# Local attention on eight cores: the mask moves from VectorE to TensorE, the subtraction of the maximum from GpSimd to VectorE

## The chip, the cores and the metric

One Trainium2 chip, eight cores. Each core runs the same program on one of eight sequences, with no traffic between cores. The metric is the device time in microseconds of the slowest core.

## The reference

Two blocks with adaptive layer norms around them. Block 0 is attention and a mixture of experts, block 1 a small attention over the heads of each token ("first attention" below: it is the kernel's stage with the names a_...) and then six local layers, 16 heads of 64, windows of 32 tokens, which take two thirds of the time. Of a local layer this is what matters:

```python
def local_attention(q, k, v):          # 16 heads, windows of w = 32 queries
    bk2, bv2 = look(bk), look(bv)      # keys, values: the window before and this one, 64
    mask = (it < jb) | (it > jb + w) | (jb == -1)
    sim = jnp.einsum('bhwie,bhwje->bhwij', bq, bk2) * QK_SCALE
    sim = jnp.where(mask, -jnp.finfo(sim.dtype).max, sim)
    attn = jax.nn.softmax(sim, -1)
    out = jnp.einsum('bhwij,bhwje->bhwie', attn, bv2)
for i in range(6):
    x = attn_layer(shift_tokens(x), Wqkv[i], q_scale[i], k_scale[i], Wo[i]) + x
    x = ffn_layer(shift_tokens(x), ln_g[i], ln_b[i], W1[i], b1[i], W2[i], b2[i]) + x
```

attn_layer projects to q, k, v, normalizes q and k per head, rotates them, runs local_attention and projects back; ffn_layer is a layer norm, two matmuls, a gelu gate and a matmul.

## The kernel before

A core holds 512 tokens of 128 features. A local layer cuts them into four tiles of 128 tokens; two tiles are a pair, so six layers have 12 pairs and 24 tiles. The engines meet only through semaphores, and the order of each engine's work is a list written by hand: TENSOR_SLOT, SCALAR_SLOT, VECTOR_SLOT, POOL_SLOT (GpSimd) and SYNC_SLOT. An entry such as ("mask", 2, 1, 0) says: in slot k do step mask for pair k - 2, tile 1 of the pair, block 0. All engines walk the slots; one slot is one period of the trace. The last number of a TensorE entry is the PSUM bank (four banks of 128 x 512 f32, `la_banks`); moved[j] counts how often bank j has been read out and may be written again.

A tile's steps: project (TensorE, L1524), squares (ScalarE), rope and sums (VectorE: rotation products L1903 and L1908, sums of squares L1887 and L1890), rotate (GpSimd L1714; for the last tile's keys VectorE's rotate_last, L1915), inverse_norms (ScalarE L1769, L1771), scale (GpSimd L1724), turn (TensorE transposes, L1541), take_q and take_k (ScalarE L1784, L1795, out of PSUM), score (TensorE L1555). A tile's scores are two blocks, u = 0 and 1, of two windows each: 128 partitions are 2 windows x 2 heads x 32 queries, the 512 columns are 8 head pairs x 64 keys. "Block (1,0)" below is tile 1 of the pair, u = 0. Then, per block: mask (VectorE L1926 adds the bf16 mask, a 64-column table spread over the 8 head pairs by a stride of zero, and moves the sum from PSUM to `la_pr` in SBUF; L1930 takes the maximum of each 64), center (GpSimd L1732 subtracts it in place), exps (ScalarE L1810, two activations), totals (VectorE L1935 and a reciprocal), normalize (GpSimd L1738), turn_weights (L1563), take_weights (L1829), weigh (L1584), take_weighed (L1837), out (output projection, L1597), add_x (VectorE residual, L1944). The feed-forward of a pair runs in between: ff_center L1608, ff_mean L1614, ff_rstd (ScalarE L1850, L1852), ff_norm (VectorE L1951, and L1955, a multiply and add of 128 x 256 from SBUF to SBUF), ff_up L1621 and L1622, gelus L1863 between two table loads (L1855, L1866), ff_gate L1962, ff_down L1631, ff_add L1971.

The first attention has a score step of its own with three of the same operations: L1153 writes a bf16 mask into the bank by a matmul with the identity, L1270 takes the maximum from PSUM, and L1275 subtracts it from PSUM into SBUF.

Of the kernel before, what the change touches and what calls it, by code (L numbers as in the profile page):

```python
# [10 lines left out]
ALU = mybir.AluOpType  # L11
# [6 lines left out]
P = 128  # L18
TT = T // P
# [1338 lines left out]
class LocalLayers:  # L1358
# [75 lines left out]
    def run(self, A, result):  # L1434
# [4 lines left out]
            "scaled turned scored maxima_ready centered exp_ready totals_ready rtotals_ready weights_ready "  # L1439
# [7 lines left out]
        with ExitStack() as ctx:  # L1447
# [41 lines left out]
            with nc.Block() as block:  # L1489
                @block.tensor  # L1490
                def _(pe):
# [52 lines left out]
                    def score(n, u, _):  # L1544
# [6 lines left out]

                        for p in range(NPAIR):
                            for w in (2 * u, 2 * u + 1):
                                r, at = HALF * (w % 2), P * i + WIN * w
                                mm = pe.matmul(to[r:r + HALF, HALF * p:HALF * p + HALF], qb[:, n % 2, p, w, :],  # L1555
                                               kt[:, p, at:at + 2 * WIN], start=True, stop=True, skip_group_check=True)
# [132 lines left out]
                def _(pool):  # L1689
# [38 lines left out]
                    def center(n, u):  # L1728

                        i, count = (2 * n + u) % 4, 2 * n + u + 1  # L1730
                        pool.wait_ge(sem["maxima_ready"], count)
                        pool.tensor_tensor(pr[:, u, :, :], pr[:, u, :, :], mx[:, i, :].unsqueeze(2).broadcast_to([P, NPAIR, 2 * WIN]),  # L1732
                                           ALU.subtract).then_inc(sem["centered"], 1)

# [12 lines left out]
                    steps = dict(tables=next_tables, rotate=rotate, scale=scale, center=center, normalize=normalize)  # L1747
# [8 lines left out]
                def _(act):  # L1756
# [41 lines left out]
                    def exps(n, u):  # L1798
                        act.wait_ge(sem["centered"], 2 * n + u + 1)
# [82 lines left out]
                def _(dve):  # L1882
# [34 lines left out]
                    def mask(n, u):  # L1917

                        i, count = (2 * n + u) % 4, 2 * n + u + 1
                        j, used = place[("score", n, u)]  # L1920
                        first = 1 if (n % TT == 0 and u == 0) else 0
                        dve.wait_ge(sem["scored"], count)
                        if n:

                            dve.wait_ge(sem["exp_ready"], 2 * (n - 1) + u + 1)
                        dve.tensor_tensor(pr[:, u, :, :], mid[:, j, :].rearrange("p (a k) -> p a k", a=NPAIR),  # L1926
                                          me.mask[:, first, :].unsqueeze(1).broadcast_to([P, NPAIR, 2 * WIN]),
                                          ALU.add).then_inc(moved[j], 1)
                        dve.wait_ge(moved[j], used)
                        dve.tensor_reduce(mx[:, i, :], pr[:, u, :, :], AX_X, ALU.max).then_inc(sem["maxima_ready"], 1)  # L1930
# [48 lines left out]
                    dve.wait_ge(me.mask_loaded, 16)  # L1979
# [6 lines left out]
                    steps = dict(sums=sums, rope=rope, rotate_last=rotate_last, mask=mask, totals=totals, add_x=add_x,  # L1986
# [18 lines left out]
              "take_q take_k take_v exps take_weights take_weighed sums rope mask center totals add_x").split()  # L2005
# [23 lines left out]
    ("rope", 2, 1, 1), ("add_x", 3, 1), ("sums", 2, 1, 1), ("mask", 2, 0, 0), ("rotate_last", 2, 1), ("ff_norm", 3),  # L2029
    ("mask", 2, 0, 1), ("totals", 2, 0, 0), ("ff_gate", 3, 0), ("ff_gate", 3, 1), ("ff_gate", 3, 2), ("ff_add", 3),  # L2030
    ("mask", 2, 1, 0), ("totals", 2, 0, 1), ("mask", 2, 1, 1), ("totals", 2, 1, 0), ("rope", 1, 0, 0), ("sums", 1, 0, 0),
# [3 lines left out]
    ("scale", 3, 1, 1), ("center", 3, 0, 1), ("tables", 2), ("normalize", 3, 0, 0), ("center", 3, 1, 0),  # L2035
    ("normalize", 3, 0, 1), ("center", 3, 1, 1), ("normalize", 3, 1, 0), ("rotate", 2, 0, 0), ("normalize", 3, 1, 1),
# [93 lines left out]
```

## Time and profile before

| | us |
|---|---|
| median of 3 runs | 769.81 |
| the runs | 769.41, 769.81, 777.26 |
| span of the profiled execution, core 2 (slowest) | 767.4 |
| spans of the other cores in it | 757.7 to 765.4 |
| busy of the span: TensorE 652.0, VectorE 528.7, ScalarE 465.7, GpSimd 348.5 | |

The profiled execution is one execution on the chip, and its own time is the span of core 2, from its first to its last instruction; the device time of a run lies a little above such a span (769.81 against 767.4 us). All rows below are of core 2. Times in them are microseconds from the start of the span. Ends of matmuls are modelled, so of a row of matmuls the start of the next one is the surer number.

### The profile page before, as it was taken

The page shows a single profiled execution, that of the slowest core. Times are in us where ns is not written, and L with a number is a line of the kernel's source. Part 1 is how long each engine was busy: PE and PEld are TensorE (multiplying, and loading weights), DVE is VectorE, ACT ScalarE, POOL GpSimd, SP SyncE. Part 2 cuts the span into 40 slices and gives each one's busy share as a digit, 9 for nine tenths or more (in the row PEclk, how much of TensorE's full clock was granted, in tenths as well). Part 3 has the DMA queues.
Part 4 walks back from the last instruction along what each step waited for, and adds up shares of the span by engine and source line. Part 5 has one row for each costly group of instructions (what it writes and reads, how often), then busy time and mean ns, then how long its engine had stood idle before and what let it go on. Part 6 is the DMA issues. An engine that isn't in the chain of part 4 may idle for free.

```text
span 767.4 us, 14624 instructions; the slowest of 8 cores (757.7 to 767.4 us)
## 1 busy us (share of the span) xinstructions
PE 652.0 (85%) x5622; PEld 428.8 (56%) x5622; DVE 528.7 (69%) x840; ACT 465.7 (61%) x823; POOL 348.5 (45%) x233
## 2 busy tenths in 40 slices
PE   5159997899798479898989898989898989999885
PEld 3112222444377157676766766666676767677673
DVE  2557641610364888888887879787979697979733
ACT  3004575535331348786959596968777778777772
POOL 4100000011110578666765676677757675757630
PEclk9655799899999879999999999999999999999996
DMA  4520007461000001040103310331015010401010
GB/s 123 109 67 1 2 5 223 127 196 45 0 1 1 1 0 43 1 129 2 42 2 77 108 43 1 77 107 44 1 22 162 2 43 1 98 1 43 1 43 14
DMA packets 31301, 38.52 MB, mean 50 GB/s; under 512 B 12699, under 2 KB 23713, under 8 KB 30321
## 3 DMA queue, kind: packets, MB, share of 16 engines
q1 hardware_dynamic: 29577, 35.12, 16.4%
q10 hardware_dynamic: 792, 1.84, 1.2%
q0 software_dynamic: 864, 0.63, 0.7%
q8 instruction: 45, 0.74, 0.4%
q14 instruction: 23, 0.19, 0.1%
HBM read 27.35 MB, written 1.05 MB: 37 GB/s over the span
## 4 chain that ended last, share of the span: by engine, by line
DVE 20%; issue 16%; PE 16%; ACT 13%; POOL 3%; ACTq 0%; DVEq 0%; POOLq 0%
DVE la_ss L1887 5%; PE la_banks L1555 5%; PE la_banks L1597 4%; DVE la_t L1908 4%; DVE la_ss L1890 4%; ACT la_qb L1784 3%; DVE la_sum L1935 3%; ACT la_pn L1810 2%; ACT L1855 2%; POOL la_pr L1732 2%; ACT la_kt L1795 2%; PE la_banks L1541 2%; ACT la_sq L1762 1%; ACT la_ff_gate L1863 1%; DVE la_pr L1926 1%
## 5 line engine op out<-in xcount | busy, mean ns | idle before, releaser
L1714 POOL TENSOR_TENSOR la_t<-la_t 128x1024 f32<-128x1024 f32 x36 | 84.9, 2359 | 47.8 <-DVE la_t L1908 45.4
L1524 PE MATMUL la_wide_banks<-la_wqkv,xa 128*128 128x512 f32 x192 | 93.0, 609 | 7.7 <-POOL la_vn L1751 5.8
L1732 POOL TENSOR_TENSOR la_pr<-la_pr,la_max 128x512 f32<-128x512 f32 x48 | 60.9, 1268 | 85.2 <-DVE la_max L1930 85.2
L1724 POOL TENSOR_TENSOR la_qkn<-la_t,la_rn 128x1024 f32<-128x1024 f32 x48 | 91.8, 1912 | 10.8 <-POOL la_t L1714 8.3
L1738 POOL TENSOR_TENSOR la_pn<-la_pn,la_rsum 128x768 f32<-128x768 f32 x48 | 70.5, 1469 | 23.6 <-DVE la_rsum L1937 22.0
L1541 PE MATMUL la_banks<-square,la_qkn 128*128 128x128 f32 x384 | 55.4, 284 | 27.2 <-ACT la_qb L1784 24.1
L1541 PEld LDWEIGHTS la_banks<-square,la_qkn 128*128 128x128 f32 x384 | 44.0, 143 | 41.3 <-ACT la_qb L1784 27.1
L1597 PE MATMUL la_banks<-la_os,la_wo 128*128 128x128 f32 x384 | 59.9, 321 | 7.2 <-ACT la_os L1837 5.9
L1810 ACT ACTIVATE la_pn<-la_pr 64x512 f32<-64x512 f32 x96 | 60.3, 628 | 4.8 <-POOL la_pr L1732 3.6
L1597 PEld LDWEIGHTS la_banks<-la_os,la_wo 128*128 128x128 f32 x384 | 55.7, 231 | 12.5 <-ACT la_os L1837 12.5
L1829 ACT ACTIVATE la_pt<-la_banks 96x512 f32<-96x512 f32 (+1 forms) x96 | 53.0, 592 | 15.6 <-PE la_banks L1563 15.5
L1903 DVE TENSOR_TENSOR la_t<-la_wide_banks,la_cs 128x1024 f32<-128x1024 f32 x48 | 58.1, 1210 | 5.3 <-ACT la_sq L1762 5.0
L625 DVE TENSOR_REDUCE a_max<-a_ring 128x1 f32<-128x512 f32 x64 | 40.6, 686 | 30.3 <-PE a_ring L487 30.3
L1908 DVE TENSOR_TENSOR la_t<-la_wide_banks,la_cs 128x512 f32<-128x512 f32 x96 | 61.4, 681 | 0.0
L1555 PE MATMUL la_banks<-la_kt,la_qb 128*64 128x64 f32 x1536 | 54.4, 229 | 7.3 <-ACT la_kt L1795 7.3
L1555 PEld LDWEIGHTS la_banks<-la_kt,la_qb 128*64 128x64 f32 x1536 | 49.9, 142 | 17.3 <-ACT la_kt L1795 12.3
L1784 ACT ACTIVATE la_qb<-la_banks 64x512 f32<-64x512 f32 x96 | 56.5, 589 | 3.9 <-PE la_banks L1541 3.0
L1887 DVE TENSOR_REDUCE la_ss<-la_sq 128x16 f32<-128x1024 f32 x48 | 58.3, 1214 | 0.7
L1935 DVE TENSOR_REDUCE la_sum<-la_pn 128x8 f32<-128x768 f32 x48 | 45.5, 947 | 18.6 <-ACT la_pn L1810 17.8
L1890 DVE TENSOR_SCALAR la_ss<-la_ss 128x16 f32<-128x16 f32 x48 | 55.9, 1165 | 1.7
L1563 PE MATMUL la_banks<-square,la_pn 128*96 128x128 f32 (+1 forms) x384 | 54.8, 276 | 2.2 <-POOL la_pn L1738 1.3
L877 POOL MEMSET rt_parts<- 128x384 f32 x1 | 0.4, 417 | 121.3 <-POOLq L702 121.3
(264 smaller groups left out, 1269.5 us busy)
## 6 DMA issues: line engine op xcount, KB each, us to landing
la_wqkv<-in_L_ffn_Wqkv SPq DMA_DIRECT2D x6, 1536.0 KB, 8.4
la_vp<-la_vn SPq DMA_DIRECT2D x24, 256.0 KB, 3.3
la_wo<-in_L_ffn_Wo SPq DMA_DIRECT2D x6, 512.0 KB
la_vp<-la_vn SPq DMA_DIRECT2D x24, 128.0 KB, 2.6
moe_w<-in_L_ffn_w SPq DMA_DIRECT2D x1, 2048.0 KB, 11.6
la_w<-in_L_ffn_W SPq DMA_DIRECT2D x6, 341.0 KB
a_stacked<-a_scratch ACTq DMA_DIRECT2D x3, 288.0 KB
a_stacked<-a_scratch SPq DMA_DIRECT2D x3, 288.0 KB
```

The costliest lines, as they stand in the source:

```text
L1524: mm = pe.matmul(to[:, half, :], x, me.wqkv[:, w, at:at + BANK], start=True, stop=True)
L1541: tr = pe.transpose(to[:, P * j:P * j + P], qkn[:, m, at:at + P], S.ident[:, :])
L1555: mm = pe.matmul(to[r:r + HALF, HALF * p:HALF * p + HALF], qb[:, n % 2, p, w, :], kt[:, p, at:at + 2 * WIN], start=True, stop=True, skip_g ...
L1597: mm = pe.matmul(to[:, 0:P], me.wo[:, layer_of(n) % 2, p, :], os_[:, n % 2, p, :], start=(p == 0), stop=(p == NPAIR - 1))
L1714: pool.tensor_tensor(t1[:, m, :], t1[:, m, :], t2[:, m, :], ALU.add).then_inc(sem["rotated"], 1)
L1724: pool.tensor_tensor(qkn[:, m, :].rearrange("p (h d) -> p h d", h=H2), t1[:, m, :].rearrange("p (h d) -> p h d", h=H2), rn[:, m, :].unsque ...
L1732: pool.tensor_tensor(pr[:, u, :, :], pr[:, u, :, :], mx[:, i, :].unsqueeze(2).broadcast_to([P, NPAIR, 2 * WIN]), ALU.subtract).then_inc(se ...
L1784: ins = act.activation(qb[r, n % 2, 4 * g:4 * g + 4, :, WIN * half:WIN * half + WIN], mid[r, j, :].rearrange("p (a w t) -> p a w t", a=4, ...
L1810: ins = act.activation(pn[r, i, :, at:at + 2 * WIN], pr[r, u, :, :], ACT.Exp, scale=QK_SCALE)
L1887: dve.tensor_reduce(ss[:, m, :], sq[:, m, :].rearrange("p (h d) -> p h d", h=H2), AX_X, ALU.add).then_inc(sem["raw_sums"], 1)
L1890: dve.tensor_scalar(ss[:, m, :], ss[:, m, :], 1e-24, None, ALU.max).then_inc(sem["sums_ready"], 1)
L1908: ins = dve.tensor_tensor(to2[:, :, to], raw[:, :, other], cs[:, w, 1, i, m, to].unsqueeze(1).broadcast_to([P, H2, hd]), ALU.mult)
```

## The change

For each score block TensorE first multiplies the identity with the bf16 mask into the bank (start), and the 16 score matmuls add to it. VectorE takes the maximum straight from PSUM and then subtracts it from PSUM into SBUF; that subtraction frees the bank and releases ScalarE's exponentials. GpSimd's subtraction and the semaphore "centered" go. VectorE's wait for the mask's load becomes one of TensorE ahead of the first scores. In the order lists "center" stands where VectorE's "mask" stood, and GpSimd's four "center" entries are taken out; the other entries keep their order.

```diff
+                        if n == 0 and u == 0:
+                            pe.wait_ge(me.mask_loaded, 16)
+                        first = 1 if (n % TT == 0 and u == 0) else 0
+                        pe.matmul(to[:, :], S.identb[:, :], me.mask[:, first, :].unsqueeze(1).broadcast_to([P, NPAIR, 2 * WIN]),
+                                  start=True, stop=False, skip_group_check=True)
                         for p in range(NPAIR):
                             for w in (2 * u, 2 * u + 1):
                                 r, at = HALF * (w % 2), P * i + WIN * w
                                 mm = pe.matmul(to[r:r + HALF, HALF * p:HALF * p + HALF], qb[:, n % 2, p, w, :],
-                                               kt[:, p, at:at + 2 * WIN], start=True, stop=True, skip_group_check=True)
+                                               kt[:, p, at:at + 2 * WIN], start=False, stop=True, skip_group_check=True)
                         mm.then_inc(sem["scored"], 1)
...
-                    def center(n, u):
-
-                        i, count = (2 * n + u) % 4, 2 * n + u + 1
-                        pool.wait_ge(sem["maxima_ready"], count)
-                        pool.tensor_tensor(pr[:, u, :, :], pr[:, u, :, :], mx[:, i, :].unsqueeze(2).broadcast_to([P, NPAIR, 2 * WIN]),
-                                           ALU.subtract).then_inc(sem["centered"], 1)
...
-                        act.wait_ge(sem["centered"], 2 * n + u + 1)
+                        j, used = place[("score", n, u)]
+                        act.wait_ge(moved[j], used)
...
-                    def mask(n, u):
+                    def center(n, u):
 
                         i, count = (2 * n + u) % 4, 2 * n + u + 1
-                        j, used = place[("score", n, u)]
-                        first = 1 if (n % TT == 0 and u == 0) else 0
+                        j, _ = place[("score", n, u)]
+                        scores = mid[:, j, :].rearrange("p (a k) -> p a k", a=NPAIR)
                         dve.wait_ge(sem["scored"], count)
+                        dve.tensor_reduce(mx[:, i, :], scores, AX_X, ALU.max).then_inc(sem["maxima_ready"], 1)
                         if n:
 
                             dve.wait_ge(sem["exp_ready"], 2 * (n - 1) + u + 1)
-                        dve.tensor_tensor(pr[:, u, :, :], mid[:, j, :].rearrange("p (a k) -> p a k", a=NPAIR),
-                                          me.mask[:, first, :].unsqueeze(1).broadcast_to([P, NPAIR, 2 * WIN]),
-                                          ALU.add).then_inc(moved[j], 1)
-                        dve.wait_ge(moved[j], used)
-                        dve.tensor_reduce(mx[:, i, :], pr[:, u, :, :], AX_X, ALU.max).then_inc(sem["maxima_ready"], 1)
+                        dve.wait_ge(sem["maxima_ready"], count)
+                        dve.tensor_tensor(pr[:, u, :, :], scores, mx[:, i, :].unsqueeze(2).broadcast_to([P, NPAIR, 2 * WIN]),
+                                          ALU.subtract).then_inc(moved[j], 1)
...
-                    dve.wait_ge(me.mask_loaded, 16)
...
-    ("rope", 2, 1, 1), ("add_x", 3, 1), ("sums", 2, 1, 1), ("mask", 2, 0, 0), ("rotate_last", 2, 1), ("ff_norm", 3),
-    ("mask", 2, 0, 1), ("totals", 2, 0, 0), ("ff_gate", 3, 0), ("ff_gate", 3, 1), ("ff_gate", 3, 2), ("ff_add", 3),
-    ("mask", 2, 1, 0), ("totals", 2, 0, 1), ("mask", 2, 1, 1), ("totals", 2, 1, 0), ("rope", 1, 0, 0), ("sums", 1, 0, 0),
+    ("rope", 2, 1, 1), ("add_x", 3, 1), ("sums", 2, 1, 1), ("center", 2, 0, 0), ("rotate_last", 2, 1), ("ff_norm", 3),
+    ("center", 2, 0, 1), ("totals", 2, 0, 0), ("ff_gate", 3, 0), ("ff_gate", 3, 1), ("ff_gate", 3, 2), ("ff_add", 3),
+    ("center", 2, 1, 0), ("totals", 2, 0, 1), ("center", 2, 1, 1), ("totals", 2, 1, 0), ("rope", 1, 0, 0), ("sums", 1, 0, 0),
...
-    ("scale", 3, 1, 1), ("center", 3, 0, 1), ("tables", 2), ("normalize", 3, 0, 0), ("center", 3, 1, 0),
-    ("normalize", 3, 0, 1), ("center", 3, 1, 1), ("normalize", 3, 1, 0), ("rotate", 2, 0, 0), ("normalize", 3, 1, 1),
-    ("scale", 2, 0, 0), ("rotate", 2, 0, 1), ("scale", 2, 0, 1), ("rotate", 2, 1, 0), ("scale", 2, 1, 0),
-    ("center", 2, 0, 0),
+    ("scale", 3, 1, 1), ("tables", 2), ("normalize", 3, 0, 0), ("normalize", 3, 0, 1), ("normalize", 3, 1, 0),
+    ("rotate", 2, 0, 0), ("normalize", 3, 1, 1), ("scale", 2, 0, 0), ("rotate", 2, 0, 1), ("scale", 2, 0, 1),
+    ("rotate", 2, 1, 0), ("scale", 2, 1, 0),
```

The lists of step names lose "mask" as well; nothing else changes.

## Rows read from the trace of the kernel before

**Rows 1.** The page: the span, and busy time by engine.

```profile
span 767.4 us, 14624 instructions; the slowest of 8 cores (757.7 to 767.4 us)
...
PE 652.0 (85%) x5622; PEld 428.8 (56%) x5622; DVE 528.7 (69%) x840; ACT 465.7 (61%) x823; POOL 348.5 (45%) x233
```

**Rows 2.** Chain of waits, core 2: start us, us, what ran.

```profile
532.47 1.05 POOL la_pr L1732
...
534.85 0.97 DVE la_sum L1935
```

**Rows 3.** Timeline of VectorE, core 2: start us, us, instruction, idle before.

```profile
516.75 0.59 DVE L1944 TENSOR_TENSOR xb<-la_banks,xa 64x128 f32<-64x128 f32 x2 [1.44 <-PE la_banks L1597]
...
534.09 0.69 DVE L1930 TENSOR_REDUCE la_max<-la_pr 128x8 f32<-128x512 f32 x1
```

**Rows 4.** Timeline of ScalarE, core 2.

```profile
521.04 2.41 ACT L1784 ACTIVATE la_qb<-la_banks 64x512 f32<-64x512 f32 x4
...
528.56 1.08 ACT L1795 ACTIVATE la_kt<-la_banks 128x512 f32<-128x512 f32 x2
...
529.53 1.26 ACT L1810 ACTIVATE la_pn<-la_pr 64x512 f32<-64x512 f32 x2
...
533.55 1.27 ACT L1810 ACTIVATE la_pn<-la_pr 64x512 f32<-64x512 f32 x2 [0.32 <-POOL la_pr L1732]
```

**Rows 5.** Timeline of GpSimd, core 2.

```profile
520.32 1.95 POOL L1732 TENSOR_TENSOR la_pr<-la_pr,la_max 128x512 f32<-128x512 f32 x1 [3.32 <-DVE la_max L1930]
...
522.24 1.95 POOL L1724 TENSOR_TENSOR la_qkn<-la_t,la_rn 128x1024 f32<-128x1024 f32 x1
```

**Rows 6.** Timeline of TensorE, core 2, two periods.

```profile
474.22 2.02 PE L1597 MATMUL la_banks<-la_os,la_wo 128*128 128x128 f32 x16 [0.53 <-ACT la_os L1837]
...
511.85 1.31 PE L1541 MATMUL la_banks<-square,la_qkn 128*128 128x128 f32 x8 [2.07 <-ACT la_qb L1784]
...
513.48 3.23 PE L1597 MATMUL la_banks<-la_os,la_wo 128*128 128x128 f32 x16 [0.31 <-ACT la_os L1837]
...
516.64 1.15 PE L1555 MATMUL la_banks<-la_kt,la_qb 128*64 128x64 f32 x32
...
522.56 0.64 PE L1621 MATMUL la_banks<-la_ff_h,la_w 128*128 128x256 f32 x2
...
527.88 1.56 PE L1631 MATMUL la_banks<-la_ff_hidden,la_w 128*128 128x256 f32 x6
...
529.79 2.08 PE L1555 MATMUL la_banks<-la_kt,la_qb 128*64 128x64 f32 x64 [0.34 <-ACT la_kt L1795]
```

**Rows 7.** Groups by line and shape from 290 us on: count | busy, mean ns | idle.

```profile
L1732 POOL TENSOR_TENSOR la_pr<-la_pr,la_max 128x512 f32<-128x512 f32 x46 | 57.9, 1258 | 83.4 <-DVE la_max L1930 83.4
...
L1926 DVE TENSOR_TENSOR la_pr<-la_banks,la_mask 128x512 f32<-128x512 f32 x46 | 31.2, 678 | 7.3 <-PE la_banks L1555 7.0
...
L1930 DVE TENSOR_REDUCE la_max<-la_pr 128x8 f32<-128x512 f32 x46 | 31.6, 686 | 1.6
```

**Rows 8.** Groups by line and shape, 200 to 300 us (first attention).

```profile
L1275 DVE TENSOR_TENSOR a_p<-a_s,a_max 128x512 f32<-128x512 f32 x4 | 2.8, 692 | 0.1
...
L1270 DVE TENSOR_REDUCE a_max<-a_s 128x4 f32<-128x512 f32 x4 | 2.7, 676 | 4.0 <-PE a_s L1157 4.0
```

**Rows 9.** Timeline of TensorE in the first attention.

```profile
219.95 0.39 PE L1153 MATMUL a_s<-a_mask,identb 128*128 128x512 bf16 x1
...
220.18 1.95 PE L1157 MATMUL a_s<-a_k,a_q 128*128 128x128 f32 x16
```

**Rows 10.** Timeline of VectorE: rotation's last addition, norm with GpSimd busy and silent.

```profile
520.16 1.21 DVE L1915 TENSOR_TENSOR la_t<-la_t 128x1024 f32<-128x1024 f32 x1
...
521.74 0.68 DVE L1955 TENSOR_SCALAR la_ff_h<-la_ff_work,la_ln 128x256 f32<-128x256 f32 x1
...
752.26 0.41 DVE L1955 TENSOR_SCALAR la_ff_h<-la_ff_work,la_ln 128x256 f32<-128x256 f32 x1
```

**Rows 11.** Windows: busy by engine in one us, then granted clock (0.50), DMA, GB/s.

```profile
514.00:515.00 1.00, 1.00 (x7) 1.00 (x6) 1.00 (x3) 0.98 (x3) 1.00 (x1) 0.50 0.00 0
```

More of the change, by code:

```diff
@@ L1438, in run @@
             "zeroed weights_zeroed tables_ready projected squared raw_sums sums_ready ln_step norms_ready rotated rotated_last "
-            "scaled turned scored maxima_ready centered exp_ready totals_ready rtotals_ready weights_ready "
+            "scaled turned scored maxima_ready exp_ready totals_ready rtotals_ready weights_ready "
             "weights_turned weighed out_done v_done ff_centered ff_squared ff_var ff_ln ff_rstd ff_scaled ff_normed "
@@ L1746, in _ @@
                     pool.wait_ge(me.loaded, 32)
-                    steps = dict(tables=next_tables, rotate=rotate, scale=scale, center=center, normalize=normalize)
+                    steps = dict(tables=next_tables, rotate=rotate, scale=scale, normalize=normalize)
                     tables(0)
@@ L1985, in _ @@
                     clear(3)
-                    steps = dict(sums=sums, rope=rope, rotate_last=rotate_last, mask=mask, totals=totals, add_x=add_x,
+                    steps = dict(sums=sums, rope=rope, rotate_last=rotate_last, center=center, totals=totals, add_x=add_x,
                                  ff_norm=ff_norm, ff_gate=ff_gate, ff_add=ff_add)
@@ L2004 @@
 TILE_STEPS = ("project values turn score turn_weights weigh out lay rotate rotate_last scale normalize squares inverse_norms "
-              "take_q take_k take_v exps take_weights take_weighed sums rope mask center totals add_x").split()
+              "take_q take_k take_v exps take_weights take_weighed sums rope center totals add_x").split()
 WIDE_USES = ("project", "values")
```

## The prediction

> **What bounds the kernel now.** I read the page first for the shares: the program spans 767.4 us, TensorE is busy 85% of it, VectorE 69%, ScalarE 61%, GpSimd 45% [rows 1]. No engine is full, so the shares decide nothing, and GpSimd, from which the change takes most, has the most room. Next the chain of waits. From about 257 us to the end it repeats once per pair of token tiles, twelve times, some 40 us each: VectorE through the rotations and sums, ScalarE, the output projection on TensorE, the scores, the feed-forward, ScalarE's table loads, the second tile's scores, and VectorE again. It does name GpSimd's subtraction (1.05 us, once per period) between VectorE's maximum and ScalarE's exponentials [rows 2]. That step is the change's apparent prize, so the engines' timelines around it have to say whether something else is ready at the same moment.
>
> It is. In the period shown, the exponentials of score block (1,0) begin at 533.55 and end at 534.82, and the total over them begins on VectorE at 534.85 [rows 2, 4]. But VectorE was working on the mask and the maximum of block (1,1) until 534.09 + 0.69 = 534.78 [rows 3]. So the GpSimd step leads the other path by 0.07 us. For the other three blocks of a period it leads nothing: ScalarE reaches the exponentials of (0,0) only after four take_q steps (521.04 to 523.45), while GpSimd had finished at 522.27 [rows 4, 5]; those of (0,1) begin at 529.53 without idle time before them, four us after their subtraction, and (1,1) is alike.
>
> TensorE matters here by its order, not by its share. It is late in one stretch, which runs from the output projection of the pair's second tile to the second tile's scores: it projects from 513.48, the scores of (0,0) follow at 516.64 without a gap, and behind them come centring, the scores of (0,1), the variance and the transposes; in the end the scores of (1,0) start at 529.79, after a 0.34 us wait for ScalarE's take_k [rows 6].
>
> **The change part by part.**
>
> VectorE. Per block it drops the mask addition (678 ns) and the maximum from SBUF (686 ns) and gets a maximum from PSUM and a subtraction from PSUM [rows 7]. The first attention does just these two on the same sizes: 676 and 692 ns [rows 8]. 1.364 us becomes 1.368 us: nothing. The subtraction waits for the maximum as the maximum waited for the mask.
>
> GpSimd. 48 subtractions of 1.26 us go, 60 us of busy time [rows 7]. On the end of the program: at most 0.07 us for block (1,0), so 12 x 0.07 = 0.8 us; next late there is VectorE itself.
>
> TensorE. Each block gets one bf16 matmul of 128 x 512 ahead of its 16 score matmuls. The first attention has this matmul in front of its own scores. The row gives 0.39 us for it, but matmuls overlap; what counts is start to next start, 219.95 to 220.18 [rows 9]: 0.23 us, and 0.21 to 0.22 us at its three other places. I take 0.22 us. That one read a mask written out four times, here it is a stride-zero broadcast, which no row shows. The upper bound is the duration itself, 0.38 us; the lower bound is what a matmul costs under cover, 0. Its weight load is bf16 and comes under the work before it. I stay near 0.22, since shape and type are the same.
> Of four per period three are on the chain. (0,0): it starts right behind the projection, and centring waits for nothing but TensorE (VectorE's residual addition ends at 517.34 [rows 3], before the scores of (0,0) do at 517.8). (0,1): it stands ahead of the variance matmul, whose result ScalarE takes at once and then begins take_q. (1,0): the mask matmul stands behind the waits for take_k, so TensorE cannot use its 0.34 us of idle time for it. (1,1): its scores are done at 531.9, and VectorE begins its mask, 0.68 us ahead of the maximum at 534.09, some 1.5 us later [rows 3, 6]; covered by that, and if the cover were gone it would cost 0.22 us too. Together 3 x 0.22 = 0.66 us per period, 12 x 0.66 = 7.9 us. The project, transpose and weighing work after it moves by 0.88 us against VectorE's 0.66 us; it was 0.4 us or more early there, and 2 us of idle time before take_q [rows 6] absorb it.
>
> The bank. VectorE frees it after the subtraction, 0.7 us later than after the mask. The first to want one is the transpose that reuses (0,0)'s bank, at about 520.9 in the new order; VectorE's two steps would end at 518.83 + 1.42 = 520.25. The others have over 1 us. Nothing, or 0.2 us per period if VectorE slips.
>
> The moved wait for the mask load lies before the first scores and costs nothing: the load was issued hundreds of us earlier.
>
> GpSimd's freed slot. This is the step that could bite. scale(1,1) stood behind the subtraction of (0,0) and started at 522.24 [rows 5]; it really needs only the rotation's last addition, over at 521.37 [rows 10]. It will start near 521.47 and run 1.9 us, to 523.4. VectorE's scale-and-shift of the feed-forward norm (line 1955) comes at 521.74. Today it takes 0.68 us, 0.41 us where GpSimd is silent [rows 10], and ends 0.15 us after GpSimd's instruction. So GpSimd's instruction holds it, and a longer one will: it would end at 523.55, 1.13 us later. The feed-forward matmuls then start at 523.65 instead of 522.56 [rows 6], of which 0.44 us is the two masks' anyway. From their start to the end of ff_down the rows give 529.44 - 522.56 = 6.88 us, of which the last matmul's tail of 0.2 us can overlap with what follows; I estimate TensorE free at 530.3 to 530.5, while ScalarE's take_k (528.56 + 1.08 now), 0.44 us later, lets the scores go at 530.23. So 0.1 to 0.3 us per period, or 0 if the tail is longer; with no slack at all it would be 1.09 - 0.44 = 0.65 us. I take the low end, 0.1 us in the eight periods with the late projection and 0 in the others, where the norm comes earlier against take_q. The Trainium skill, "SBUF — State Buffer", section "Who interferes with whom", says that GpSimd and a VectorE instruction of this kind lock the shared port pair for a whole instruction and that issue order decides who blocks. The trace agrees (0.68 us against 0.41 us).
>
> The sum: +7.9 us masks, -0.8 us handshake, +0.8 us port, which cancel. With +7.9 us the profiled span goes from 767.4 to 775.3 us. The median of the runs is 769.81 us, 2.4 us above that span; moved by the same amount it gives 777.7, so 778 us.
>
> **The rivals.**
> The clock stays up. After TensorE's 2.07 us idle the granted clock falls to 0.50, the level of 1.2 GHz, and the projection takes 3.23 us, in other periods 2.02 us [rows 6, 11]; 8 of the 12 periods of this core show 3.0 to 3.65 us. From projection to projection the seven periods with a fall take 40.4 us on average, the three without 39.26 us (474.22 to 513.48), so a fall costs 1.17 us. The masks' work on TensorE shortens the idle time by 0.2 us. If the clock then never fell, 8 x 1.17 = 9.4 us come back and the result is 768.5 us, not slower. For it: each fall follows that idle stretch, and none comes elsewhere in a period. Against: it is still 1.85 us, and three periods with the same 2.06 us idle show no fall, so idle length alone isn't what decides; the falls may as well become 11 (+3.5 us). This decides from the point at which all falls are gone.
> The chain is as the chain view says. If GpSimd's 1.12 us (subtraction and handshake) came off each period, 12 x 1.12 = 13.4 us, less 7.9 us: 764 us. Against it stands VectorE's 534.78. It needs VectorE to be idle before the total, which the maximum at 534.09 denies.
> The port bites in full: 11 x 0.65 = 7 us on top, less the 0.8 us counted: 784 us. It decides as soon as take_k doesn't cover TensorE's delay.
> The broadcast mask is slow: 0.38 us instead of 0.22 us, 36 x 0.16 = 5.8 us on top: 784 us.
>
> **How the numbers follow.** Forecast 778 us with 0.58 (its own range 775 to 781); port or slow mask 0.2; clock up 0.12, of which some ends between; the chain taken at its word 0.1. The range leaves out part of the last and the far end of the slow ones: 767 to 784 us. A measurement of this kernel tells about 1% from no change, that is 762.1 to 777.5 us. The forecast lies just past that edge; about half of its weight falls within it, together with the clock's. Slower by over 1%: 0.5; within: 0.39; faster: 0.11.
>
> **What would show it.** Right: L1926 and L1930 replaced by two groups near 0.68 us; 48 bf16 matmuls with 0.22 us to the next start; ScalarE begins the exponentials of (1,0) no more than 0.5 us earlier against the scores, and the total on VectorE right behind its subtraction of (1,1); periods longer by some 0.7 us; line 1955 at some 1.8 us. Wrong: VectorE idle before the total, a different count of slow projections, a wait of a transpose on VectorE's subtraction, or the scores of (1,0) starting on TensorE's own time well after take_k.

## The result, and the profile after

In one series of 20 runs each the changed kernel had a median of 787.9 us (775.88 to 816.48) and the kernel before 774.22 us (768.1 to 805.81). Over half of those runs of the changed kernel had a die at a lower clock, so the comparison of the undisturbed runs counts: 1.0078 times the time before, 95% interval 1.004 to 1.0116, which is 3 to 9 us slower. A second series on one chip gave 1.0147 (1.0097 to 1.0197). Forecast were 778 us against 769.81 us, a ratio of 1.0106: the direction is right, and the size lies between the two series. By the prediction's own classes the first series falls in "within 1%" (chance 0.39) and the second in "slower by over 1%" (0.5). Both effects are under 2% of the time.

The page of the changed kernel, slowest core (core 5): the span, busy time by engine, and the two costliest groups of GpSimd, with the idle time ahead of them behind the second bar.

```profile
span 781.0 us, 14673 instructions; the slowest of 8 cores (769.8 to 781.0 us)
...
PE 678.6 (87%) x5670; PEld 441.5 (57%) x5670; DVE 538.1 (69%) x840; ACT 467.3 (60%) x823; POOL 289.0 (37%) x185
...
L1736 POOL TENSOR_TENSOR la_pn<-la_pn,la_rsum 128x768 f32<-128x768 f32 x48 | 70.5, 1469 | 133.4 <-DVE la_rsum L1935 133.4
L1729 POOL TENSOR_TENSOR la_qkn<-la_t,la_rn 128x1024 f32<-128x1024 f32 x48 | 91.3, 1902 | 60.1 <-DVE la_t L1914 47.7
```

GpSimd lost 59.5 us of busy time against [rows 1] (348.5 to 289.0 us) and nothing came of it. Where before it waited for VectorE's maxima, it now waits for VectorE's reciprocals and for the rotation's last addition (133 and 48 us of idle time). TensorE gained 27 us, which is more than 48 masks of 0.39 us (19 us): core 5 ran with a lower clock. The mean over the span stands below; between 200 and 350 us it was 0.79 on core 5 and 0.93 on core 6.

```profile
core 5: 781.0 us, clock 0.897
core 6: 770.0 us, clock 0.925
```

So the readings of the changed kernel below are of core 6, whose clock was as before (0.924 on that core). First its groups by line and shape, from 290 us on.

```profile
L1927 DVE TENSOR_TENSOR la_pr<-la_banks,la_max 128x512 f32<-128x512 f32 x44 | 30.5, 692 | 4.9 <-DVE la_max L1922 0.5
L1922 DVE TENSOR_REDUCE la_max<-la_banks 128x8 f32<-128x512 f32 x44 | 29.7, 675 | 5.4 <-PE la_banks L1560 5.1
...
L1555 PE MATMUL la_banks<-la_mask,identb 128*128 128x512 bf16 x44 | 17.2, 391 | 1.2 <-ACT la_kt L1793 1.0
```

The two VectorE steps that replace those of [rows 7] take 675 and 692 ns; before they took 678 and 686 ns, and in the first attention 676 and 692 ns [rows 8]. Next TensorE's timeline through the late stretch of one period.

```profile
391.81 0.38 PE L1555 MATMUL la_banks<-la_mask,identb 128*128 128x512 bf16 x1 [0.16 <-ACT la_kt L1793]
392.12 1.15 PE L1560 MATMUL la_banks<-la_kt,la_qb 128*64 128x64 f32 x32
393.20 0.70 PE L1613 MATMUL la_banks<-xb,square 128*128 128x256 f32 x2
393.74 0.38 PE L1555 MATMUL la_banks<-la_mask,identb 128*128 128x512 bf16 x1
394.05 1.15 PE L1560 MATMUL la_banks<-la_kt,la_qb 128*64 128x64 f32 x32
...
398.63 0.67 PE L1626 MATMUL la_banks<-la_ff_h,la_w 128*128 128x256 f32 x2 [0.21 <-issue]
...
403.88 1.46 PE L1636 MATMUL la_banks<-la_ff_hidden,la_w 128*128 128x256 f32 x6
405.49 0.38 PE L1555 MATMUL la_banks<-la_mask,identb 128*128 128x512 bf16 x1
405.79 1.15 PE L1560 MATMUL la_banks<-la_kt,la_qb 128*64 128x64 f32 x32
```

Read the starts. The mask of (1,0) starts at 405.49 and its scores at 405.79, so 0.30 us where I took 0.22 us; the mask of (0,1) also needs 0.31 us up to its scores (393.74 to 394.05), but it starts 0.54 us after the centring matmuls, where in the period of [rows 6] the scores started 0.63 us after theirs (517.72 to 518.35). A mask in a running row of matmuls thus costs 0.22 us net, a mask right behind a wait 0.30 us. VectorE, ScalarE and GpSimd in the same period:

```profile
397.28 1.24 DVE L1953 TENSOR_SCALAR la_ff_h<-la_ff_work,la_ln 128x256 f32<-128x256 f32 x1
...
406.99 0.69 DVE L1922 TENSOR_REDUCE la_max<-la_banks 128x8 f32<-128x512 f32 x1 [0.62 <-PE la_banks L1560]
407.79 0.69 DVE L1927 TENSOR_TENSOR la_pr<-la_banks,la_max 128x512 f32<-128x512 f32 x1
408.40 0.94 DVE L1933 TENSOR_REDUCE la_sum<-la_pn 128x8 f32<-128x768 f32 x1
...
409.49 0.64 DVE L1922 TENSOR_REDUCE la_max<-la_banks 128x8 f32<-128x512 f32 x1
410.24 0.69 DVE L1927 TENSOR_TENSOR la_pr<-la_banks,la_max 128x512 f32<-128x512 f32 x1
410.88 0.95 DVE L1933 TENSOR_REDUCE la_sum<-la_pn 128x8 f32<-128x768 f32 x1
...
411.99 1.22 DVE L1902 TENSOR_TENSOR la_t<-la_wide_banks,la_cs 128x1024 f32<-128x1024 f32 x1
```

```profile
408.96 0.59 ACT L1828 ACTIVATE la_pt<-la_banks 96x512 f32<-96x512 f32 x1 [0.51 <-PE la_banks L1568]
409.58 1.27 ACT L1809 ACTIVATE la_pn<-la_pr 64x512 f32<-64x512 f32 x2
```

```profile
396.47 1.90 POOL L1729 TENSOR_TENSOR la_qkn<-la_t,la_rn 128x1024 f32<-128x1024 f32 x1 [3.33 <-DVE la_t L1914]
401.74 1.47 POOL L1736 TENSOR_TENSOR la_pn<-la_pn,la_rsum 128x768 f32<-128x768 f32 x1 [3.37 <-DVE la_rsum L1935]
```

VectorE's part is as long as before: from the first step on (1,0) to the next rotation 406.99 to 411.99 is 5.00 us, before 530.98 to 535.96, 4.98 us. GpSimd's step is gone, and the total over (1,0) starts right behind the subtraction of (1,1), as [rows 3] said it would. The exponentials of (1,0) did not come earlier either: they start 2.59 us after VectorE's first step on the block, before 533.55 - 530.98 = 2.57 us. ScalarE no longer waits for GpSimd there, but for TensorE's turn_weights (L1568), which stands behind the mask and the scores of (1,1). The scale (396.47) starts as soon as the rotation allows, and the norm's last step (397.28) takes 1.24 us where it took 0.68 us [rows 10]; it ends at 398.52, 0.15 us after GpSimd's 398.37.

To compare kernels by more than one period, I cut every period of all eight cores at the same five starts and took medians. Periods with a lower clock elsewhere too (over 43 us, and the first ones of four cores in y_before_noclamp and y_after_noclamp) are left out of the columns. "Ten periods" is the time from the first to the eleventh second projection, the median of the eight cores. "U" are periods whose second projection ran at full clock (2.0 us), "D" those in which the granted clock had fallen (2.6 us and more). The columns: second projection to centring, to the variance matmul, to ff_up, to VectorE's first step on (1,0), to the rotation of the next pair, to the next second projection, in us. x_after is a second profile of the changed kernel; the kernel before was profiled once. "Falls" counts all 12 second projections of a core.

```
kernel           kind  n   proj->centre ->var ->ff_up ->(1,0) ->rotation ->proj  period  falls per core  ten periods
before           U    25   3.27   1.71   3.13   8.43   4.98  17.75   39.26    7.9 of 12   400.85
before           D    55   4.60   1.71   3.13   8.43   4.98  17.72   40.57
changed          U    27   3.57   1.93   3.49   8.38   4.99  17.75   40.11    6.4         410.38
changed          D    51   4.79   1.93   3.81   8.07   4.99  17.74   41.33
x_after          U    24   3.57   1.93   3.49   8.38   4.99  17.75   40.11    7.1         410.24
x_after          D    56   4.79   1.93   3.81   8.06   4.99  17.74   41.34
x_before_plus    U    31   3.57   1.93   4.20   8.06   4.99  17.75   40.50    6.1         410.29
x_before_plus    D    49   4.74   1.93   3.13   8.74   4.99  17.72   41.23
x_no_mask        U     8   3.27   1.71   4.02   7.85   4.95  17.74   39.53   10.0         407.87
x_no_mask        D    72   4.39   1.71   4.25   7.85   4.95  17.73   40.89
x_scale_held     U    24   3.57   1.93   3.13   8.74   4.99  17.75   40.11    7.9         410.03
x_scale_held     D    55   4.82   1.93   3.13   8.74   4.99  17.72   41.36
x_mask_written   U    27   3.57   1.93   3.49   8.38   4.99  17.75   40.11    6.6         410.57
x_mask_written   D    53   4.74   1.93   3.81   8.06   4.99  17.74   41.36
x_mask_early     U    34   3.50   1.93   3.57   8.07   4.99  17.75   39.80    6.8         407.19
x_mask_early     D    46   4.67   1.93   3.81   8.06   4.99  17.73   41.23
x_combined       U    23   3.50   1.93   3.13   8.43   5.00  17.75   39.73    8.0         407.33
x_combined       D    57   4.75   1.93   3.13   8.43   5.00  17.73   40.99
x_before_noclamp U    80   3.07   1.71   3.13   8.43   4.98  14.72   36.03    0.0         360.40
y_before_noclamp U    72   3.07   1.71   3.13   8.43   4.98  14.72   36.03    0.0
y_after_noclamp  U    72   3.38   1.93   3.41   8.46   4.99  15.17   37.32    0.0
y_combined_nocl. U    80   3.30   1.93   3.13   8.43   5.00  15.17   36.94    0.0
```

The change costs 0.85 us in a U period and 0.76 us in a D period. All of it lies in the first four columns; the stretch that held GpSimd's step, the fifth, did not move. Ten whole periods grew by 9.5 us (400.85 to 410.38, and 410.24 in the second profile), the shorter stretch to the twelfth second projection fell by 0.4 us (32.0 to 31.6), so this part of the program costs 9.1 us. The falls do not lower that by much. One costs 1.2 us on average over all D periods before (1.31 us between the two medians), and within the ten periods they are 6.9 before and 6.4 and 7.0 in the two profiles of the changed kernel; the rest of the difference lies in the last two projections of a core. In whole runs, the median span of all cores in the undisturbed runs of one chip rose by as much, from 763.9 to 773.2 us.

### The profile page after: what moved, and what is told of

Its sections match the earlier page's. It is cut to its first block, busy times and chain, and to the rows that moved or that the text cites. A ratio compares the mean times of both kernels' runs of the same rounds, so it can differ in the third digit from the quotient of the medians.

```text
span 781.0 us, 14673 instructions; the slowest of 8 cores (769.8 to 781.0 us)
## 1 busy us (share of the span) xinstructions
PE 678.6 (87%) x5670; PEld 441.5 (57%) x5670; DVE 538.1 (69%) x840; ACT 467.3 (60%) x823; POOL 289.0 (37%) x185
## 4 chain that ended last, share of the span: by engine, by line
PE 25%; DVE 21%; issue 12%; ACT 9%; POOL 1%; DVEq 0%; ACTq 0%; POOLq 0%
PE la_banks L1560 6%; DVE la_ss L1886 5%; DVE la_t L1907 4%; DVE la_ss L1889 3%; DVE la_sum L1933 3%; PE la_banks L1602 3%; PE la_wide_banks L1532 3%; PE la_banks L1541 2%; ACT la_qb L1782 2%; DVE la_pr L1927 2%; PE la_wide_banks L1524 2%; ACT la_sq L1760 2%; DVE la_max L1922 2%; PE la_banks L1626 2%; PE la_banks L1555 1%
## 5 line engine op out<-in xcount | busy, mean ns | idle before, releaser
L1524 PE MATMUL la_wide_banks<-la_wqkv,xa 128*128 128x512 f32 x192 | 96.9, 630 | 6.7 <-POOL la_vn L1749 5.5
L1541 PE MATMUL la_banks<-square,la_qkn 128*128 128x128 f32 x384 | 57.4, 291 | 22.7 <-ACT la_qb L1782 19.9
L1602 PE MATMUL la_banks<-la_os,la_wo 128*128 128x128 f32 x384 | 56.6, 309 | 5.5 <-ACT la_os L1836 5.5
L1889 DVE TENSOR_SCALAR la_ss<-la_ss 128x16 f32<-128x16 f32 x48 | 57.7, 1202 | 1.7
L1602 PEld LDWEIGHTS la_banks<-la_os,la_wo 128*128 128x128 f32 x384 | 52.8, 221 | 10.5 <-ACT la_os L1836 10.5
L1560 PE MATMUL la_banks<-la_kt,la_qb 128*64 128x64 f32 x1536 | 58.1, 232 | 0.0
L1568 PE MATMUL la_banks<-square,la_pn 128*96 128x128 f32 (+1 forms) x384 | 56.3, 281 | 1.8 <-POOL la_pn L1736 1.0
L1568 PEld LDWEIGHTS la_banks<-square,la_pn 128*96 128x96 f32 (+1 forms) x384 | 43.7, 136 | 22.8 <-issue 17.7
L1760 ACT ACTIVATE la_sq<-la_wide_banks 128x1024 f32<-128x1024 f32 x48 | 49.2, 1025 | 11.5 <-PE la_wide_banks L1524 11.0
```

Source lines behind the costliest of these rows:

```text
L1524: mm = pe.matmul(to[:, half, :], x, me.wqkv[:, w, at:at + BANK], start=True, stop=True)
L1541: tr = pe.transpose(to[:, P * j:P * j + P], qkn[:, m, at:at + P], S.ident[:, :])
L1568: tr = pe.transpose(to[0:keys, P * j:P * j + P], pn[:, (2 * n + u) % 4, NPAIR // 2 * v + j, 0:keys], S.ident[:, :])
L1602: mm = pe.matmul(to[:, 0:P], me.wo[:, layer_of(n) % 2, p, :], os_[:, n % 2, p, :], start=(p == 0), stop=(p == NPAIR - 1))
L1889: dve.tensor_scalar(ss[:, m, :], ss[:, m, :], 1e-24, None, ALU.max).then_inc(sem["sums_ready"], 1)
```

## The experiments

The theories: A, TensorE's order (the masks stand on the chain, GpSimd's step did not); B, the chain view taken at its word (GpSimd's step did count, and the masks cost more); C, the port (the masks are covered, the late norm step costs the time). The first four kernels ran on one chip, the next four on another, the last three on a third. The ratios below are times against runs of the kernel before on the same chip, the profiles of the table against its one profile.

**The changed kernel again.** No edit.

> The changed kernel again, beside the others of this call. Theory A (TensorE's order): the four mask matmuls stand on the chain and cost 0.3 us each from start to next start, so 0.7 to 1.0 us per period and 8 to 11 us in spans of undisturbed cores; 1.008 to 1.014 times the kernel before. Theory B (the handshake counted): GpSimd's 1.1 us per period did come back (13 us), and the masks cost some 20 us. Theory C (the port): the masks are nearly covered and the feed-forward norm's wait for GpSimd's earlier scale makes the difference. All three give the same number here.

1.0147 (1.0097 to 1.0197). Its periods are those of the first profile of the changed kernel (U 40.11 us).

**Half of the change: the masks alone.** In the kernel before:

```diff
+                        pe.matmul(to[:, :], S.identb[:, :], me.mask[:, first, :].unsqueeze(1).broadcast_to([P, NPAIR, 2 * WIN]),
+                                  start=True, stop=False, skip_group_check=True)
                         for p in range(NPAIR):
```

The scores keep start=True.

> The kernel before with only the bf16 mask matmul added ahead of each block's score matmuls; these still overwrite the bank, VectorE still adds the mask and GpSimd still subtracts, so the result is unchanged. A: +7 to +10 us on the kernel before, within 3 us of the changed kernel. B: +20 us, 13 us above the changed kernel. C: +0 to +3 us.

1.0123 (1.0082 to 1.0164), some 9 us, as A had it. Ten periods take 410.29 us, where the changed kernel takes 410.2 to 410.4 us, and the median core span of the undisturbed runs is 773.2 us for both. So the masks alone are enough for the whole cost. B asked for 13 us above the changed kernel, C for nearly nothing. TensorE, and VectorE's norm step, of core 1:

```profile
393.26 0.38 PE L1555 MATMUL la_banks<-la_mask,identb 128*128 128x512 bf16 x1 [0.16 <-ACT la_kt L1800]
393.57 1.15 PE L1560 MATMUL la_banks<-la_kt,la_qb 128*64 128x64 f32 x32
...
400.78 0.67 PE L1626 MATMUL la_banks<-la_ff_h,la_w 128*128 128x256 f32 x2 [0.90 <-issue]
...
406.03 1.46 PE L1636 MATMUL la_banks<-la_ff_hidden,la_w 128*128 128x256 f32 x6
407.33 0.38 PE L1555 MATMUL la_banks<-la_mask,identb 128*128 128x512 bf16 x1
```

```profile
398.74 1.94 DVE L1960 TENSOR_SCALAR la_ff_h<-la_ff_work,la_ln 128x256 f32<-128x256 f32 x1
```

The first two columns of the table grow by 0.30 and 0.22 us, as in the changed kernel. The masks also move the norm step: in U periods it now comes just behind the end of GpSimd's subtraction (398.66) and meets the scale (398.63 to 400.52). It takes 1.94 us, and TensorE idles 0.90 us ahead of ff_up. That is why a U period costs 0.4 us more here than in the changed kernel. In D periods it doesn't happen.

**The other half: no mask.** In the changed kernel; the local layers' mask is left out of the computation:

```diff
-                        pe.matmul(to[:, :], S.identb[:, :], me.mask[:, first, :].unsqueeze(1).broadcast_to([P, NPAIR, 2 * WIN]),
-                                  start=True, stop=False, skip_group_check=True)
...
-                                               kt[:, p, at:at + 2 * WIN], start=False, stop=True, skip_group_check=True)
+                                               kt[:, p, at:at + 2 * WIN], start=True, stop=True, skip_group_check=True)
```

> The changed kernel without its mask matmul: the score matmuls overwrite the bank, and the mask of the local layers is left out of the computation. A: within 3 us of the kernel before (GpSimd's step gone -0.8 us, the later norm up to +3 us). B: 13 us below the kernel before. C: as slow as the changed kernel, +8 us.

1.0069 (1.0039 to 1.0099), 5 us slower, 2 us more than A allowed and far from B's 13 us faster. B falls: with GpSimd's step gone and no mask in its place, the fifth column is 4.95 us against 4.98 us. C is half right here. Nothing was added, yet a period is 0.27 to 0.32 us longer; the norm step of core 0 shows where:

```profile
312.93 1.76 DVE L1951 TENSOR_SCALAR la_ff_h<-la_ff_work,la_ln 128x256 f32<-128x256 f32 x1
```

1.76 us instead of 0.68 us. ff_up starts 0.9 to 1.1 us later (third column), and 0.58 us of it is given back in the fourth, by the wait for take_k that goes. The rest, 0.3 us per period, is 3 us in ten periods. But these are 7.0 us longer than before (407.87 us); 2.1 more of the ten projections fell (9.0 instead of 6.9), and at 1.2 us each that is 2.5 us. Why more fall, these runs don't tell. So leaving out the masks gives back only 2.5 of the 9.5 us: the two halves of the change do not add up, since the late norm takes the place of the mask of (1,0), and falls come in addition.

**The port made free.** In the changed kernel GpSimd's scale waits for the norm:

```diff
                         pool.wait_ge(sem["norms_ready"], 2 * n + m + 1)
+                        if n % 2 == 1 and m == 1 and n > 1:
+                            pool.wait_ge(sem["ff_normed"], n // 2)
```

> The changed kernel in which GpSimd's scale of the second tile's keys also waits until the previous pair's feed-forward norm is done, so that the norm's last VectorE step finds the port free: it should take 0.41 us instead of 1.4 us. A: 0 to 3 us below the changed kernel, since TensorE is free at about the moment when take_k is done. C: back at the kernel before, 8 us below the changed kernel. B: as A.

1.0124 (1.0082 to 1.0167), within the scatter of the changed kernel on the same chip. The norm step of its core 0 (durations in ns, least, median, greatest):

```profile
L1955 DVE TENSOR_SCALAR la_ff_h<-la_ff_work,la_ln x12: 411/412/415, 317.2 to 757.1; 128x256 f32<-128x256 f32 x12
```

TensorE ahead of the scores of (1,0):

```profile
406.75 0.38 PE L1555 MATMUL la_banks<-la_mask,identb 128*128 128x512 bf16 x1 [0.35 <-ACT la_kt L1795]
```

The norm step is undisturbed in all twelve periods, 0.41 us, and the period is the same 40.11 us. The third column is back at 3.13 us, and the fourth is 8.74 us = 8.43 + 0.31: ScalarE's take_k is now the last to arrive, and the mask of (1,0) stands behind it. So with the masks in place the late norm costs nothing and without them 0.3 us: the port and the mask of (1,0) delay parallel paths, and either alone lengthens a period by some 0.3 us. C falls as the account of the whole: 0.30 and 0.22 us of the period, in the first two columns, come with the masks and go with them, whatever the port does. For the last 0.31 us either cause is enough.

**The mask written out.** A contiguous table of 8 copies instead of the stride-zero read:

```diff
+                    for i in range(2):
+                        ins = dve.tensor_copy(mask8[:, i, :, :], me.mask[:, i, :].unsqueeze(1).broadcast_to([P, NPAIR, 2 * WIN]))
...
-                        pe.matmul(to[:, :], S.identb[:, :], me.mask[:, first, :].unsqueeze(1).broadcast_to([P, NPAIR, 2 * WIN]),
+                        pe.matmul(to[:, :], S.identb[:, :], mask8[:, first, :, :].rearrange("p a k -> p (a k)"),
```

> The changed kernel with the mask written out eight times in SBUF once, so that the mask matmul reads 512 contiguous bf16 columns and no stride-zero broadcast. If the broadcast is why the matmul takes 0.31 us from start to next start instead of the first attention's 0.22 us, the pitch falls to 0.22 us and the time by 3 x 0.09 x 12 = 3 us. If the pitch is that of the step from a full-width bf16 matmul to the half-width score matmuls, nothing moves.

1.0127 (1.0101 to 1.0153); the U period is 40.11 us, as before the edit. TensorE of core 5:

```profile
407.72 0.38 PE L1556 MATMUL la_banks<-la_mask,identb 128*128 128x512 bf16 x1 [0.16 <-ACT la_kt L1794]
408.02 1.15 PE L1561 MATMUL la_banks<-la_kt,la_qb 128*64 128x64 f32 x32
```

Still 0.30 us. The broadcast costs nothing. By exclusion the pitch belongs to the step from this matmul to the score matmuls; no run shows that directly.

**The mask ahead of the waits.** The mask matmul moves up, behind the wait for its bank only:

```diff
                         i, to = n % TT, bank("score", n, u)
+                        pe.matmul(to[:, :], S.identb[:, :], me.mask[:, first, :].unsqueeze(1).broadcast_to([P, NPAIR, 2 * WIN]),
+                                  start=True, stop=False, skip_group_check=True)
                         for m in range(2):
...
-                        pe.matmul(to[:, :], S.identb[:, :], me.mask[:, first, :].unsqueeze(1).broadcast_to([P, NPAIR, 2 * WIN]),
-                                  start=True, stop=False, skip_group_check=True)
```

> The changed kernel with the mask matmul ahead of the waits for take_q and take_k instead of behind them; the wait for the bank stays. Where TensorE idles ahead of the scores of (1,0) or (0,0) the mask is then free. Theory A: 0 to 0.3 us per period, and only in periods in which TensorE waits for take_k there: 1 to 3 us in all, since in the others TensorE has no idle time left ahead of these scores.

1.0078 (1.0042 to 1.0114), against 1.0127 for the written mask on the same chip; the intervals overlap, the periods decide. U: 39.80 us, 0.31 us less; D: 41.23 us, 0.1 us less; ten periods: 407.2 us, 3.4 us less. TensorE of core 1, in a period where it leads:

```profile
402.01 0.67 PE L1626 MATMUL la_banks<-la_ff_h,la_w 128*128 128x256 f32 x2 [0.53 <-issue]
...
407.27 1.46 PE L1636 MATMUL la_banks<-la_ff_hidden,la_w 128*128 128x256 f32 x6
408.57 0.38 PE L1549 MATMUL la_banks<-la_mask,identb 128*128 128x512 bf16 x1
408.88 1.15 PE L1560 MATMUL la_banks<-la_kt,la_qb 128*64 128x64 f32 x32
```

TensorE idles 0.53 us ahead of ff_up, for the norm, and from there on TensorE has no gap: ff_down, mask and scores follow without one. The port is the limit here that the held scale takes away.

**All three.** The mask written out, its matmul early, and the scale held.

> Written mask, early mask and held scale together. With the norm early again TensorE waits for take_k in every period, and the early mask of (1,0) hides in that wait. Theory A: two masks of 0.22 to 0.31 us per period stay on the chain, 5 to 8 us above the kernel before, 3 to 6 us below the changed kernel. Theory C: at the kernel before or below.

1.0071 (1.0043 to 1.0099), 5.5 us above the kernel before, as A had it. U 39.73 us: the mask of (1,0) is hidden (fourth column 8.43 us, as before), and those of (0,0) and (0,1) remain, 0.23 + 0.22 us.

**The clamp.** The norm's step showed the port only once per period. The clamp behind each sum of squares is the same kind of instruction: 1165 ns on average for 16 columns, between 174 and 2305 ns, four times a period. VectorE and GpSimd of the kernel before, core 2:

```profile
518.62 0.17 DVE L1890 TENSOR_SCALAR la_ss<-la_ss 128x16 f32<-128x16 f32 x1
...
545.36 2.30 DVE L1890 TENSOR_SCALAR la_ss<-la_ss 128x16 f32<-128x16 f32 x1
...
549.44 0.87 DVE L1890 TENSOR_SCALAR la_ss<-la_ss 128x16 f32<-128x16 f32 x1
```

```profile
545.27 2.35 POOL L1714 TENSOR_TENSOR la_t<-la_t 128x1024 f32<-128x1024 f32 x1
548.38 1.90 POOL L1724 TENSOR_TENSOR la_qkn<-la_t,la_rn 128x1024 f32<-128x1024 f32 x1 [0.76 <-POOL la_t L1714]
```

Both long clamps start while a GpSimd instruction runs and end 0.03 us after it. On all eight cores 296 of the 384 clamps are long, and each ends 27 to 38 ns after the GpSimd instruction that ran when it started; the other 88 find GpSimd silent and take 0.17 us. So the length is a wait for GpSimd. What it costs is seen when the clamp goes:

```diff
-                        dve.wait_ge(sem["raw_sums"], 2 * n + m + 1)
-                        dve.tensor_scalar(ss[:, m, :], ss[:, m, :], 1e-24, None, ALU.max).then_inc(sem["sums_ready"], 1)
...
-                        act.activation(rn[:, m, :], ss[:, m, :], ACT.Ln, scale=LN_RANGE)
+                        act.activation(rn[:, m, :], ss[:, m, :], ACT.Ln, scale=LN_RANGE, bias=tiny[:, 0:1])
```

> The kernel before, in which VectorE's clamp of the sums of squares at 1e-24 (a 128 x 16 tensor_scalar, line 1890, 1.17 us on average, 0.17 us where GpSimd is silent) goes, and the logarithm that follows on ScalarE adds 1e-24 as its bias instead. If the clamp waits for GpSimd's instruction as the norm's step does, 3 of its 4 places per period lie on the chain with 1.1, 2.1 and 0.7 us of waiting: up to 3.9 us per period, 20 to 45 us off the kernel before. If these long durations were only idle time that the profile shows as busy, it is 4 x 0.17 us per period, 0 to 8 us.

0.9351 (0.9324 to 0.9378): 723.72 us against 773.27 us, 50 us, more than the 20 to 45 us expected. The period without a fall went from 39.26 to 36.03 us, 3.2 us x 12 = 39 us, and 7.9 falls of 1.2 us each, some 9 us, are gone as well. The chain of core 4 around the second projection, and three lines of the page:

```profile
417.24 1.46 PE la_banks L1542 x12
418.70 1.79 PE la_banks L1598 x16
...
420.53 1.15 PE la_banks L1556 x32
```

```profile
span 722.5 us, 14576 instructions; the slowest of 8 cores (711.7 to 722.5 us)
...
PE 634.9 (88%) x5619; PEld 419.0 (58%) x5622; DVE 472.9 (65%) x793; ACT 467.3 (65%) x823; POOL 348.2 (48%) x233
...
PEclk8655799998999989999999999999999999999998
```

Transposes, projection and scores follow each other with no wait for take_q, where TensorE idled 2.07 us before [rows 6]; its only idle time over 0.1 us in such a period is 0.35 us for take_k ahead of (1,0). No projection was slow on any core (0 falls of 96). The clamp became an addition of 1e-24, which matters only for a row of zeros.

**Does the change pay there?** The same edit in three kernels, on a third chip.

> The kernel before without the clamp on VectorE, once more, as the base for the next two on the same chip: 0.93 to 0.94 times the kernel before.

> The changed kernel without the clamp on VectorE. If the masks still stand on TensorE's part of the chain, it is 0.8 us per period slower than the kernel before without the clamp, 8 to 10 us. If without the clamp's waits another engine leads (GpSimd, whose 1.05 us step per block then counts), the change gains: up to 1 us per period, 12 us faster.

> Written mask, early mask and held scale, without the clamp: 0.4 us per period above the kernel before without the clamp if TensorE leads, 5 us; below it if GpSimd leads.

0.9361 (0.9303 to 0.9418), 0.9516 (0.9457 to 0.9576) and 0.9481 (0.9415 to 0.9548). Their periods, medians over eight cores, are 36.03, 37.32 and 36.94 us, so the change costs 1.29 us per period, more than the 0.8 us expected, and does not pay here either: the median core span of the undisturbed runs is 715.0, 728.1 and 722.0 us. With TensorE leading nearly all the way round, all four masks count. The columns give 0.31 us for (0,0), 0.22 us for (0,1), 0.31 us for (1,0), there together with the late norm, and 0.45 us up to the next second projection, which holds the mask of (1,1) and before had slack. In the third kernel the mask of (1,0) hides in the wait for take_k (fourth column 8.43 us, as before), and the others remain: 0.23 + 0.22 + 0.45 us, of 0.91 us. The expectation of 0.4 us for it had left out (1,1).

## Why the prediction was right, and where it was off

VectorE, nothing: right in sum, by two small errors. The subtraction starts 0.80 us after the maximum starts (406.99, 407.79), where the maximum started 0.73 us after the mask (530.98, 531.71); this 0.07 us per block may have taken what the missing handshake gave back; no run separates the two.

GpSimd, 0.07 us at most: right, 0.00 to 0.03 us was seen (fifth column). Reading which instruction ended just before the total, instead of the chain view alone, is what excluded the 13 us of the second rival. So of the term of -0.8 us next to nothing came.

TensorE, three masks of 0.22 us: the three are the right ones, their size was low. Behind a wait a mask costs 0.30 us, so 0.30 + 0.22 + 0.31 = 0.83 us per period instead of 0.66 us. The term of 7.9 us becomes 12 x 0.83 = 10.0 us, and ten whole periods measured 9.5 us. Its bounds (0 and 0.38 us) hold it. The cover of (1,1) held in this kernel (the last column stays 17.75 us) and not without the clamps (0.45 us).

The bank: right, no transpose waits for VectorE's subtraction.

GpSimd's freed slot: the collision is there and the end of the norm step is as worked out, 0.15 us behind GpSimd; x_no_mask has the foretold duration (1.76 us for 1.8 us), the changed kernel a shorter one (1.24 to 1.56 us), because the masks delay the step itself. The tie was a tie: x_scale_held has the same U period. So of the term of +0.8 us, 0.1 us in eight periods, nothing is seen; it and the handshake's -0.8 us cancelled in the sum, and both were about nothing. What the prediction did not see is that the collision and the mask of (1,0) stand in for each other: without the masks the collision costs 0.3 us per period. Here the Trainium skill, "SBUF — State Buffer", section "Who interferes with whom", lists which VectorE instructions can take the port pair: tensor_scalar can, tensor_reduce on this chip never contends. The trace agrees in both: the norm step and the clamp wait, and the sums of squares (tensor_reduce from SBUF to SBUF, L1887) take 1204 to 1222 ns in all 48 cases, also where GpSimd runs beside them.

The clock: I took the count of falls as unchanged. It went from 7.9 to 6.4 per core (7.1 in the second profile), and "a different count of slow projections" was one of the signs named for being wrong. Little time hangs on it: within the ten whole periods the counts are 6.9, 6.4 and 7.0, at 1.2 us each, and the ten grew by 9.5 us in both profiles. In x_no_mask the count rose to 10, so the idea of the first rival, that the masks' work on TensorE lowers the falls, has some support in the difference of the two kernels, but the falls did not vanish. That 778 us lies between the two series is partly chance: the two stand 5 us apart, and the masks cost about 2 us more than forecast.

What stays open: why the pitch from mask to scores is 0.30 us and in the first attention 0.22 us, where the next matmuls are 128 wide and not 64; what makes the falls rise to 10 without masks; and how the last 0.31 us of the period divides between the mask of (1,0) and the port, since each alone gives it.

## What to carry to other kernels

Before counting an engine's step as a gain, look at what ended just before the instruction that follows it: here the path with the 1.1 us step led another one by only 0.07 us. Work moved onto an engine with idle time still costs its length where that engine's order lies on the chain, and a matmul behind a wait cost more here than the same one ahead of it (0.30 against 0.23 us). An instruction whose duration ranges from 0.17 to 2.3 us for the same 16 columns is mostly waiting; look at what ends just before it does, and remove it or change its kind first.

## What was unexpected of the hardware

A VectorE tensor_scalar from SBUF to SBUF, hidden in the busy time, was the largest loss that these runs found: 48 clamps of 16 columns held the chain for 3.2 us in a period without a fall of the clock (39.26 to 36.03 us) and with them went TensorE's idle time for take_q, after which the clock had fallen; without them the kernel runs in 0.935 of the time. The profile books the wait for GpSimd as VectorE's own busy time (2.30 us for a step of 0.17 us), so idle time does not show it; the ends of the two instructions, 0.03 us apart, do.
